# Long convolution of a float32 mixer: Toeplitz tiles moving, samples stationary, tile transfers without their zero columns

**Profile.** One profiled execution on the slowest core, in us unless ns is written; L12 is line 12 of the kernel. 1 busy time (PEld: TensorE's weight loads), 2 busy tenths in 40 slices (PEclk: granted clock), 3 DMA queues, 4 the chain that ended last, 5 costly groups with the idle time before them and its releaser, 6 DMA issues. The chain is left out here.

```text
span 3525.8 us, 59564 instructions
## 1 busy us (share of the span) xinstructions
PE 2881.7 (82%) x17320; PEld 2376.9 (67%) x17320; DVE 2019.5 (57%) x4175; ACT 1536.8 (44%) x3141; POOL 866.9 (25%) x553
## 2 busy tenths in 40 slices
PE   5888786962679999989999948799589999569996
PEld 2444433541368999988899934799466666459996
DVE  3444443138779999988999958622343535431113
ACT  4566571000067787877778834200123232113333
POOL 0000000000058887777787820000000000000001
PEclk9887887755589999999999969555766787569998
DMA  3011004001089999988899930565000000010000
GB/s 91 30 43 43 33 34 130 0 1 47 1 223 228 227 228 229 232 217 214 218 224 234 232 71 9 100 115 101 19 1 1 0 0 1 3 50 16 7 1 29
DMA packets 241531, 324.55 MB, mean 92 GB/s; under 512 B 82969, under 2 KB 178724, under 8 KB 239238
## 3 DMA queue, kind: packets, MB, share of 16 engines
q1 hardware_dynamic: 192294, 260.49, 26.9%
q0 software_dynamic: 49152, 62.95, 10.2%
HBM read 277.75 MB, written 44.79 MB: 91 GB/s over the span
## 5 line engine op out<-in xcount | busy, mean ns | idle before, releaser
L1111 POOL DMA_INDIRECT sum_scratch<-ro_y,ro_target x256 | 521.1, 2035 | 156.3 <-issue 80.4
L1217 PE MATMUL bank<-ro_wc_hl,ro_h_hi 128*128 128x384 f32 x1536 | 465.6, 371 | 0.2 <-DVE ro_wc_hl L1344 0.2
L1219 PE MATMUL bank<-ro_wc_hl,ro_h_lo 128*128 128x192 f32 x1536 | 389.5, 254 | 0.0
L1122 POOL DMA_INDIRECT ro_xq<-table_scratch,ro_source x256 | 317.4, 1240 | 218.9 <-DMA ro_source<-slots_scratch 132.3
L1245 ACT ACTIVATE ro_hT<-bank,ro_b 128x256 f32<-128x256 f32 x768 | 350.8, 479 | 19.4 <-PE bank L1196 11.4
L1219 PEld LDWEIGHTS bank<-ro_wc_hl,ro_h_lo 128*128 128x128 f32 x1536 | 299.2, 195 | 0.0
L1217 PEld LDWEIGHTS bank<-ro_wc_hl,ro_h_hi 128*128 128x128 f32 x1536 | 294.0, 191 | 0.4 <-DVE ro_wc_hl L1344 0.4
L306 PE MATMUL bank<-tk_wt,tk_hT 128*96 128x512 f32 x512 | 259.0, 668 | 38.3 <-DVE tk_wt L427 38.1
L1332 DVE TENSOR_TENSOR ro_h_lo<-ro_hT,ro_h_hi 128x512 fp32r<-128x512 f32 x384 | 266.7, 694 | 13.1
L1192 PE MATMUL bank<-ro_ga_hi,ro_wa_hi 128*128 128x256 f32 x768 | 224.3, 292 | 23.9 <-ACT ro_hT L1245 16.5
L306 PEld LDWEIGHTS bank<-tk_wt,tk_hT 128*96 128x96 f32 x512 | 91.5, 184 | 197.4 <-issue 114.7
(11 more groups left out here) (388 smaller groups left out, 6865.4 us busy)
## 6 DMA issues: line engine op xcount, KB each, us to landing
ro_wc<-in_w SPq DMA_DIRECT2D x128, 576.0 KB
ro_wa<-in_w SPq DMA_DIRECT2D x128, 384.0 KB
ro_wb<-in_w SPq DMA_DIRECT2D x256, 192.0 KB
hy_T<-filters_scratch SPq DMA_DIRECT2D x96, 288.0 KB
tk_pos<-positions_scratch SPq DMA_DIRECT2D x16, 1024.0 KB, 4.8
filters_scratch<-hz SPq DMA_DIRECT2D x2, 3456.0 KB, 19.7
ro_xq<-table_scratch,ro_source POOLq DMA_INDIRECT x256
sum_scratch<-ro_y,ro_target POOLq DMA_INDIRECT x256
```

The source lines that it names most:

```text
L1111: nc.gpsimd.indirect_dma_start(out=d["sum"], out_offset=bass.IndirectOffsetOnAxis(ap=target[:, w, i:i + 1], axis=0), in_=y[:, w, i, :], in ...
L1122: nc.gpsimd.indirect_dma_start(out=xq[:, w, i, :], out_offset=None, in_=d["table"], in_offset=bass.IndirectOffsetOnAxis(ap=source[:, w, i: ...
L1217: nc.tensor.matmul(ps[:, 0:2 * D], hh, wc_hl[:, w, m, :, :].rearrange("p a d -> p (a d)"), start=(m == 0), stop=False)
L1219: mm = nc.tensor.matmul(ps[:, 0:D], hl, wc_hl[:, w, m, 0, :], start=False, stop=(m == MC - 1))
```

**Old kernel.**

- measured, median of 3 runs: 3550.43 us (3549.76 to 3586.9)
- the profiled execution's own time: 3527.8 us, span 3525.8 us
- TensorE, busy share of the whole span: 82%
- mean granted TensorE clock of the whole span: 0.812
- first and last matmul of the convolution: 2215.5 and 2483.0 us from the span's start
- first VectorE instruction of the first group's update: 2239.18 us
- issues of tile transfers: 96 of 288 KB, from 2205.9 to 2464.2 us
- VectorE, each of the four operations of one group's update: 0.69 us

**Reference program.**

```python
def _fft_conv(h, x, Bp):          # causal convolution along the positions
    n = 2 * L
    y = irfft(rfft(h, n=n, norm='forward') * rfft(x, n=n), n=n, norm='forward')[..., :L]
    return y + x * Bp
...
z = (u @ W_lin.T + b_lin).transpose(0, 2, 1)      # then a convolution of 3 taps
xs = [z[:, i * d:(i + 1) * d] for i in range(ORDER)]
v = z[:, ORDER * d:] + u.transpose(0, 2, 1)
h = h_param[:, :, :L] * (jnp.exp(alphas * t) + win_b)
h = h / jnp.sum(jnp.abs(h), axis=-2, keepdims=True)
for i in range(ORDER):
    v = v + softmax(xs[i], axis=1) * _fft_conv(h[i][None], v, Bmat[i])
v = v.transpose(0, 2, 1)
return v + v @ W_out.T + b_out
```

**Patch.**

- The roles are swapped. The channel's 32 half samples are the weights, and the whole tile of 96 x 192 moves, in one matmul for a channel. The 32 rows of output of four successive channels go to the four strips of 32 PSUM partitions, so that one group convolution fills two banks with [128, 384] each.
- ScalarE, until now idle after the exponentials, copies each bank to SBUF (`rows`). Its first copy stands behind the 32 exponentials in its program.
- TensorE turns the copies back (`back`): for each four channels one matmul against the identity for the left 96 columns, and one against a matrix `shift` for the right 96, which adds the first half's contribution to the second half's row. That is 8 matmuls with 96 columns of weights and 128 moving columns for a group convolution. VectorE's update is as before.
- The tile has two buffers for each order, and a load waits for the convolution two groups before it.
- The four transfers of a tile bring 192, 168, 144 and 120 columns instead of 192 each; GpSimd sets the columns left of them to zero, once, and the first load waits for that.

```diff
--- before.py
+++ after.py
@@ -1398,10 +1398,11 @@
 
 
     nc = k.nc
-    S = {n: k.sem("hy_" + n) for n in ("loaded", "z", "zs", "conv", "turned", "zcopy", "shift", "exp", "chain",
+    S = {n: k.sem("hy_" + n) for n in ("loaded", "z", "zs", "conv", "turned", "zcopy", "shift", "moved", "empty", "exp", "chain",
                                        "vt", "vt0", "vt1", "out", "added", "wout")}
 
-    tin, made, upd = ([k.sem(f"hy_{n}{o}") for o in range(2)] for n in ("tin", "long", "upd"))
+    made, upd, across, held = ([k.sem(f"hy_{n}{o}") for o in range(2)] for n in ("long", "upd", "across", "held"))
+    tin = [[k.sem(f"hy_tin{o}{u}") for u in range(2)] for o in range(2)]
     NT = 2 * B
     CH = 5
     with ExitStack() as ctx:
@@ -1509,7 +1510,9 @@
 
         with ExitStack() as own, nc.Block() as block:
             most, total = k.sb(own, "hy_most", [HALF, 2, NT]), k.sb(own, "hy_total", [HALF, 2, NT])
-            T = k.sb(own, "hy_T", [HALF, 2, CG, L])
+            T = k.sb(own, "hy_T", [HALF, 2, 2, CG, L])
+            rows = k.sb(own, "hy_rows", [P, 2, 2, 2 * L])
+            shift = k.sb(own, "hy_shift", [P, P])
             tmp = k.sb(own, "hy_tmp", [HALF, 2, NT, CG])
             v = z[:, :, 2 * D:3 * D]
             hp = d["filters"]
@@ -1535,42 +1538,74 @@
                 one(NCG - 1, 1, 1)
 
 
+            @block.gpsimd
+            def _(pool):
+                nc.gpsimd.memset(T[:, :, :, :, 0:HALF - FC].rearrange("p o u c l -> p (o u c) l"), 0.0).then_inc(S["empty"], 1)
+
             @block.sync
             def _(sp):
                 def load(g, o, u):
 
-                    wait(sp, made[o], g)
+                    wait(sp, across[o], 2 * g - 2)
 
                     for s in range(0, HALF, FC):
-                        src = bass.AP(hp.tensor, g * (CG * FC * FPITCH) + (o * D * FC * FPITCH + HALF - s),
-                                      [[FPITCH - 1, FC], [FC * FPITCH, CG], [1, L]])
-                        sp.dma_start(T[s:s + FC, o, :, :], src).then_inc(tin[o], 16)
-
+                        src = bass.AP(hp.tensor, g * (CG * FC * FPITCH) + (o * D * FC * FPITCH + HALF),
+                                      [[FPITCH - 1, FC], [FC * FPITCH, CG], [1, L - s]])
+                        sp.dma_start(T[s:s + FC, o, u, :, s:L], src).then_inc(tin[o][u], 16)
+
+                sp.wait_ge(S["empty"], 1)
                 groups(sp, load)
                 for o in range(2):
-                    sp.wait_ge(tin[o], NCG * 16 * (HALF // FC))
+                    for u in range(2):
+                        sp.wait_ge(tin[o][u], NCG // 2 * 16 * (HALF // FC))
 
             @block.tensor
             def _(pe):
                 def convolve(g, o, u):
-                    pe.wait_ge(tin[o], g * (16 * (HALF // FC)) + 16 * (HALF // FC))
-
+                    pe.wait_ge(tin[o][u], (g // 2 + 1) * (16 * (HALF // FC)))
+
+                    wait(pe, held[o], 2 * g)
                     if o == 1:
 
                         pe.wait_ge(upd[0], g + 1)
-                        wait(pe, upd[1], g - 1)
-                    ps = k.bank[2 * o + u][0:HALF, :].rearrange("p (c n) -> p c n", c=CG)
                     for c in range(CG):
                         vc = v[:, :, bass.ds(g * CG + c, 1)]
-                        nc.tensor.matmul(ps[:, c, :], T[:, o, c, 0:HALF], vc.rearrange("p n a -> p (n a)"),
-                                         start=True, stop=False)
-                        first = v.rearrange("p (b i) c -> p b i c", i=2)[:, :, 0, bass.ds(g * CG + c, 1)]
-                        mm = nc.tensor.matmul(ps.rearrange("p c (b i) -> p c b i", i=2)[:, c, :, 1],
-                                              T[:, o, c, HALF:L], first.rearrange("p b a -> p (b a)"),
-                                              start=False, stop=True)
+                        q, i = c // 4, c % 4
+                        mm = nc.tensor.matmul(
+                            k.bank[4 + 2 * o + q // 2][32 * i:32 * i + 32, q % 2 * L:q % 2 * L + L],
+                            vc.rearrange("p n a -> p (n a)"), T[:, o, u, c, :], start=True, stop=True)
+                        if c % 8 == 7:
+                            mm.then_inc(across[o], 1)
+
+                def back(g, o, u):
+                    pe.wait_ge(held[o], 2 * g + 2)
+                    if o == 1:
+
+                        wait(pe, upd[1], g - 1)
+                    for q in range(4):
+                        ps = k.bank[2 * o + u][0:HALF, q * P:q * P + P]
+                        at = q % 2 * L
+                        nc.tensor.matmul(ps, rows[:, o, q // 2, at:at + HALF], k.ident[:, :], start=True, stop=False)
+                        mm = nc.tensor.matmul(ps, rows[:, o, q // 2, at + HALF:at + L], shift[:, :], start=False,
+                                              stop=True)
                     mm.then_inc(made[o], 1)
 
-                groups(pe, convolve)
+                def step(g, u):
+                    convolve(g + 1, 0, 1 - u)
+                    if g == 0:
+                        back(0, 0, 0)
+                    else:
+                        back(g - 1, 1, 1 - u)
+                    convolve(g, 1, u)
+                    back(g + 1, 0, 1 - u)
+
+                pe.wait_ge(S["moved"], 2)
+                convolve(0, 0, 0)
+                for g in range(NCG - 1):
+                    step(g, g % 2)
+                convolve(NCG - 1, 1, 1)
+                back(NCG - 2, 1, 0)
+                back(NCG - 1, 1, 1)
 
             @block.scalar
             def _(act):
@@ -1583,6 +1618,16 @@
                     x = z[:, one, D:2 * D].rearrange("p n c -> p (n c)")
                     nc.scalar.activation(x, x, ACT.Exp, bias=most[:, 1, one],
                                          accum_out=total[:, 1, one]).then_inc(S["exp"], 1)
+
+                def hold(g, o, u):
+                    for i in range(2):
+                        act.wait_ge(across[o], 2 * g + (i + 1))
+
+                        wait(act, made[o], g)
+                        nc.scalar.activation(rows[:, o, i, :], k.bank[4 + 2 * o + i][:, 0:2 * L],
+                                             ACT.Copy).then_inc(held[o], 1)
+
+                groups(act, hold)
 
             @block.vector
             def _(dve):
@@ -1591,6 +1636,9 @@
                 base = sum(2 if c < 3 else 3 for c in range(CH)) * PAIRS + 2
                 ch.base = base
                 dve.wait_ge(S["chain"], base)
+
+                nc.vector.tensor_copy(shift[:, 0::2], k.nought[:, 0:P // 2]).then_inc(S["moved"], 1)
+                nc.vector.tensor_copy(shift[:, 1::2], k.ident[:, 0::2]).then_inc(S["moved"], 1)
 
                 x = [z[:, :, o * D:o * D + D] for o in range(2)]
                 ch.link(nc.vector.tensor_reduce(most[:, 0, :], x[0], AX.X, ALU.max))
```

**Forecast.** TensorE and DMA together were to set 6.3 us a group convolution; a first update some 6 us later, about 23 x 6.3 = 145 us and a short tail end the stage 93 us earlier: 3457 us, range 3415 to 3500.

**Outcome.** Faster: a run takes 2.9% less time than it did.

| | before | after |
|---|---|---|
| measured, median | 3551.4 us (4 runs) | 3452.4 us (4 runs, 3448.9 to 3454.9) |
| ratio | | 0.9705, 95% interval 0.965 to 0.976 |
| the profiled execution's own time | 3527.8 us | 3451.1 us |
| the block of the convolution, first instruction to the end of the last update | 2205.9 to 2485.6: 279.7 us | 2232.1 to 2407.8: 175.7 us |
| from there to the end of the span | 1040.2 us | 1041.3 us |

The kernel is 99 us faster, and the block of the convolution is 104 us shorter.

What follows compares the result with a forecast made beforehand.

Steps and rivals of the forecast that it cites:

- TensorE was the bound before: Convolution before the change: TensorE busy 80 of 80 us at clock 0.50, 320 ns a matmul, 10.2 us a group convolution.
- The 16 new matmuls: Swapped matmuls of one group convolution: 185 ns each as in the attention, about 3.0 us, up to 4.3 us at clock 0.50.
- The turning back: The 8 matmuls that turn the copies back: 405 ns each, 3.2 us a group convolution, half that at the high clock.
- the bound after the change: Convolution after the change: TensorE (4.7 to 7.5 us) and transfers (5.2 to 6.3 us) together set 6.3 us a group convolution.
- 23 steps of 6.3 us: Convolution from the first update on: about 23 group convolutions at 6.3 us each, 145 us, then a short tail.
- The forecast's end: Last update of the convolution: near 2392 instead of 2485 us, 93 us less.
- the 3.9 us of zeroing: GpSimd's zeroing at the convolution's start: claimed to delay only the first load, ahead of the wait for the exponentials.
- The later start: Start of the convolution: ScalarE's first copy waits for the exponentials until 2241, so the first update comes some 6 us later.
- The way to the other side: Convolution matmuls: strips don't overlap, clock stays low, 13.4 us a group convolution, kernel about 3620 us; slower given 0.03.
- The forecast's 640 ns: Time of each of the 16 convolution matmuls if strips don't overlap and the clock stays low: 16 x 640 ns.

**Why the prediction was nearly right: the bound moved from TensorE to the transfers.**

The main cause of the gain of 99 us (3551.4 to 3452.4 us): a group convolution cost TensorE 10.2 us in the kernel before and was the bound; with the samples as weights and the tiles moving it costs 4.6 us, and the block then runs as fast as its transfers, which the shorter rows and the second buffer speed up. Part of TensorE's saving is the shape and part the clock: at the clock of 0.50 that the old matmuls had, the new work takes 6.6 us, at 1.00 it takes 3.6 us, and the mean of 4.6 us came with a mean clock of 0.83. The block of the convolution went from 279.7 to 175.7 us. Of these 104 us the swap of roles alone gave 57 (block 222.3 us, kernel 3493 us). Shorter rows added to it gave 26 (to 196.5 us), and the second buffer another 21. The transfers' changes without the swap gave 16 us in the block and nothing that the kernel's time shows (ratio 0.9991, interval 0.9954 to 1.0027). So the changes to the transfers are worth 47 us behind the swap and 16 us without it: they pay where the transfers are the bound.

Point by point, the forecast was 3457 us, 5 us above what came:

- That TensorE was the bound before held. With only the transfers and buffers changed it stayed busy for 170 of 170 us, at 320 ns a matmul.
- The 16 new matmuls were put at 3.0 to 4.3 us from the attention's matmuls of the same shape, on the ground that output strips overlap. The mechanism held, the term was too large: they took 2.0 us in the mean, 2.9 us at the clock of 0.50 and 1.6 us at 1.00. With all of them written to one strip they took 5.4 us at 1.00, so four strips give 3.4 times at the same clock. Why the attention's matmuls take 185 ns each, where these take 125 ns, no run shows. The Trainium skill, "TensorE: Matmul & The Clock Gate", in "Part 3: Packing small matmuls — row/col tiling", gives 2.38 times for three column tiles of 32 with 512 moving columns; the 3.4 times for four tiles here agree in kind. The Trainium skill, "TensorEngine Tiling (Array Packing)", in "When to Use Tiling", names this change as the use for moving operands of at most 64 columns: swap the operands, then tile the columns; the trace agrees, with 32 columns that moved before and 10.2 us brought down to 4.6 us.
- The turning back was put at 1.6 us at the high clock and 3.2 us at the low one, and took more at each: 2.0 us at 1.00 and 3.7 us at 0.50, 2.6 us in the mean. The mean falls into the forecast's range because the clock was high for most of the block.
- The step that failed is the bound after the change. The forecast had TensorE and the transfers set 6.3 us together, with little waiting between them. TensorE needed 4.6 us, was busy for 73 of 100 us and waited for transfers for 20.4 of them, while the issuing engine waited for TensorE for 2.3 us. The transfers had the DMA engines busy for 0.88, with 5.5 us of work a load, and 5.5 / 0.88 is 6.2 us. With a quarter of the channels in 16 loads the kernel fell to 3415 us and a group convolution to 3.4 us; with rows at full width it rose to 3481 us. Both move with the transfers' work.
- So the sum was built at the wrong place, and its closeness is partly luck. It counted 23 steps of 6.3 us from the first update. The loads start 4.0 us into the block, right behind GpSimd's zeroing, and go on while the softmaxes are computed. The 96 issues run from 2236.1 to 2386.4 us, 150.3 us for 23.75 loads or 6.3 us each, and the rest of the 175.7 us is the landing of the last load and the last groups' work. From the first use of a finished convolution to the end it took 132.6 us, 5.8 us a step and not 6.3, since loads had landed ahead. The forecast's end was 186 us into the block, 10 us late: some 13 us too much for the steps, 3 us too little for the start. The medians differ by 5 us less than the blocks of the two profiled executions, and that brings the forecast within 5 us. That the loads did come at 6.3 us each is chance too: the forecast took this as the most that the transfers could need, and it came out of 5.5 us of work at a share of 0.88. By the same reading the 3.9 us of zeroing should be in the chain, against the forecast; no run tested that.
- The later start, "some 6 us", was 9 us (first use of a finished convolution at 43.1 instead of 34.0 us into the block). The forecast left out that TensorE runs the next group's 16 matmuls, 2.9 us, ahead of the first turning back. The transfers ran on meanwhile, at a DMA share of 0.81 between 2250 and 2275 us, until the buffers were full: the issuing engine waited 16.9 us for TensorE before 2290 us.
- The way to the other side, strips that don't overlap at a low clock and 3620 us, failed twice. The strips do overlap. And with every matmul in one strip the kernel still took 3482 us, because the clock did not stay at 0.50: it was 1.00 there, and 16 matmuls took 5.41 us, 338 ns each. The forecast's 640 ns, for the low clock, no row shows.

What stays open: how long the block would be at a clock of 0.50 throughout, since no run held it low (by the 6.6 us above TensorE would then need more than the transfers' 6.2 us; that is an estimate), and what keeps the DMA engines at 0.88 rather than 1. Waiting for TensorE isn't it, with 2.3 of 100 us.

**What to carry to other kernels.**

Where few columns move through many weights, price the swapped form: many moving columns, few weights, output in strips of 32 partitions that run at the same time; the price is a copy and a turning back, here 2.6 us of TensorE. After such a change look for the next bound in the work of the transfers, and count their pace from their first issue, not from the first result. Trim and double-buffer transfers together with the change that makes them the bound; here the same edits were worth 16 us ahead of it and 47 us behind it.

**What the runs showed of the hardware that was not expected.**

- TensorE's clock did not follow its busy time. With 32 and 16 moving columns behind weights of 96 columns it was busy for 159.5 of 160 us and was granted 0.50 (1.2 GHz) throughout. With the new matmuls (192 moving columns behind 32 of weights, then 128 behind 96) it was granted 1.00 (2.4 GHz) when busy for 126 of 126 us, with all of them in one strip, and a mean of 0.83, between the two levels, when busy for 73 of 100 us. What in the matmuls decides it, no run shows.
- Four strips of 32 output partitions ran 16 float32 matmuls of 192 columns in 1.6 us, one strip in 5.4 us, both at a clock of 1.00. At 0.50 the four strips took 2.9 us.
- Fewer bytes in as many packets did not save in proportion: 0.81 of the bytes took 0.87 of the engines' time (131.2 against 151.6 us). This agrees in direction with the Trainium skill, "DMA: Bandwidth & Descriptors", in "Why small descriptors are slow (HBM only)", by which every packet has a fixed cost beside its bytes.
- The start of the convolution, behind code that is the same in all eight kernels, lay between 2205.9 and 2245.3 us in their profiled executions. Differences of under 1% between kernels of this length are read more safely from a block's own length in the trace than from two spans.
